# Last feed-forward: one closed-form row norm, shorter rounding, a norm on ScalarE, and transposes that nobody reads

## The edit

Three helpers of the feed-forward change and three groups of TensorE transposes are added. For the input rows the two norms become one: the second factor follows from the first variance v, as 1/sqrt(v(1+1e-5)+1e-10), so that statistics, moments, ScalarE's two small operations and the normalisation run once for each tile. Rounding loses the clip at -128 (input rows), and both clips (hidden rows). The hidden rows of tile 1 are normed by ScalarE, in two halves, with a scale and a shift for each row. `keep_running` issues transposes of the identity into PSUM places whose content is not read: 32 ahead of the last `turn`, and 20 and 30 ahead of the turns of the hidden rows.

```diff
--- before.py
+++ after.py
@@ -76,6 +76,12 @@
         handle = self.ctx.enter_context(self.nc.semaphore(f"{self.stage}_{name}"))
         self.used.append(handle.num)
         return handle
+
+
+def keep_running(nc, c, place, count):
+
+    for _ in range(count):
+        nc.tensor.transpose(place, c["ident"][:], c["ident"][:])
 
 
 def clear_semaphores(nc, finished):
@@ -2329,6 +2335,9 @@
                     if s == len(SLOTS) + 1:
                         pe.wait_ge(loaded["wo"], 16)
                         rows_of_tile0(0)
+                    if s == NS - 1:
+                        pe.wait_ge(t_copied, 2 * s)
+                        keep_running(nc, c, t_ps[:, 0, 0:P], 32)
                     turn(s)
                     output(s)
                 rows_of_tile0(1)
@@ -2527,7 +2536,9 @@
         stats, mv = t.sb("stats", [P, QT, 4, 6]), t.sb("mv", [P, QT, 2])
         logvar, rstd = t.sb("logvar", [P, QT]), t.sb("rstd", [P, QT])
         peak, step, inv_step = t.sb("peak", [P, 1]), t.sb("step", [P, 1]), t.sb("inv_step", [P, 1])
-        scale, back = t.sb("scale", [P, 2, QT]), t.sb("back", [P, 1])
+        scale, back, eps_twice = t.sb("scale", [P, 2, QT]), t.sb("back", [P, 1]), t.sb("eps_twice", [P, 1])
+        shift = t.sb("shift", [P, 1])
+        shift_made, h_normed = t.sem("shift_made"), t.sem("h_normed")
         chain, moments_done, log_done, rstd_done = map(t.sem, ("chain", "moments_done", "log_done", "rstd_done"))
         rows_done, in_ready, in_turned, in_copied, y1_done, h_ready, gelu_done = map(
             t.sem, ("rows_done", "in_ready", "in_turned", "in_copied", "y1_done", "h_ready", "gelu_done"))
@@ -2548,19 +2559,24 @@
         @block.gpsimd
         def _(pool):
             nc.gpsimd.memset(back[:], -ROUND).then_inc(back_made, 1)
+            nc.gpsimd.memset(eps_twice[:], 1e-10).then_inc(back_made, 1)
 
         @block.scalar
         def _(act):
             def token_rstd(n):
-                q = slice(n // 2 % QT, n // 2 % QT + 1) if n < 2 * QT else slice(n % QT, n % QT + 1)
+                q = slice(n % QT, n % QT + 1)
                 act.wait_ge(moments_done, n + 1)
-                nc.scalar.activation(logvar[:, q], mv[:, q, 1], ACT.Ln, bias=c["eps5"][:]).then_inc(log_done, 1)
+                if n < QT:
+                    nc.scalar.activation(logvar[:, q], mv[:, q, 1], ACT.Ln, bias=eps_twice[:],
+                                         scale=1.0 + 1e-5).then_inc(log_done, 1)
+                else:
+                    nc.scalar.activation(logvar[:, q], mv[:, q, 1], ACT.Ln, bias=c["eps5"][:]).then_inc(log_done, 1)
                 act.wait_ge(log_done, n + 1)
                 nc.scalar.activation(rstd[:, q], logvar[:, q], ACT.Exp, scale=-0.5).then_inc(rstd_done, 1)
 
+            act.wait_ge(back_made, 2)
             for q in range(QT):
-                token_rstd(2 * q)
-                token_rstd(2 * q + 1)
+                token_rstd(q)
                 act.wait_ge(in_turned, q + 1)
                 nc.scalar.activation(aT1[:, :, q * P:(q + 1) * P], turned[:, q, 0:HC, :], ACT.Copy).then_inc(in_copied, 1)
             for q in range(QT):
@@ -2570,8 +2586,12 @@
                     nc.scalar.activation(h[:, q, cols], h[:, q, cols], ACT.Gelu).then_inc(gelu_done, 1)
             nc.scalar.preload_act_table_set("natural_log_exp_and_others")
             for q in range(QT):
-                token_rstd(2 * QT + q)
-            act.wait_ge(back_made, 1)
+                token_rstd(QT + q)
+            act.wait_ge(shift_made, 1)
+            for half in range(2):
+                cols = slice(half * HALF, (half + 1) * HALF)
+                nc.scalar.activation(h[:, 1, cols], h[:, 1, cols], ACT.Identity, scale=rstd[:, 1:2],
+                                     bias=shift[:]).then_inc(h_normed, 1)
             for q in range(QT):
                 for half in range(2):
                     n, cols = 2 * q + half, slice(half * HALF, (half + 1) * HALF)
@@ -2602,6 +2622,10 @@
                                                 w1q[:, k, n * CH:(n + 1) * CH], start=(k == 0), stop=(k == HC - 1))
                     last.then_inc(y1_done, 1)
             pe.wait_ge(h_ready, 8)
+            keep_running(nc, c, y_ps[:, 0, 0:P], 20)
+            pe.wait_ge(moments_done, 2 * QT)
+            keep_running(nc, c, y_ps[:, 0, 0:P], 30)
+            pe.wait_ge(rounded, 1)
             for q in range(QT):
                 for half in range(2):
                     n = 2 * q + half
@@ -2655,15 +2679,13 @@
                 if q == 1:
                     dve.wait_ge(rows_done, 1)
                 then_wait(nc.vector.tensor_tensor(x[:, q, :], x[:, q, :], rows_ps[:, q, :], ALU.add))
-                for n, source in enumerate((x, xn)):
-                    statistics(source[:, q, :], q, 0)
-                    moments(q, 1)
-                    normalise(source[:, q, :], xn[:, q, :], q, 2 * q + n)
+                statistics(x[:, q, :], q, 0)
+                moments(q, 1)
+                normalise(x[:, q, :], xn[:, q, :], q, q)
                 src = xn[:, q, :]
                 find_steps(src, scale[:, 0, q:q + 1], wmean[:, 0:1])
                 then_wait(nc.vector.tensor_scalar(src, src, inv_step[:], ROUND, ALU.mult, ALU.add))
-                then_wait(nc.vector.tensor_scalar(src, src, ROUND, 127.0, ALU.subtract, ALU.min))
-                nc.vector.tensor_scalar(inq[:, q, :], src, -128.0, None, ALU.max).then_inc(in_ready, 1)
+                nc.vector.tensor_scalar(inq[:, q, :], src, ROUND, 127.0, ALU.subtract, ALU.min).then_inc(in_ready, 1)
 
             def hidden(q, n):
                 cols = slice(n * CH, (n + 1) * CH)
@@ -2676,12 +2698,18 @@
                 statistics(h[:, q, n * CH:(n + 1) * CH], q, n)
 
             def hidden_rounded(q):
-                normalise(h[:, q, :], h[:, q, :], q, 2 * QT + q)
+                if q == 0:
+                    normalise(h[:, 0, :], h[:, 0, :], 0, QT)
+                    dve.wait_ge(moments_done, 2 * QT)
+                    dve.wait_ge(rstd_done, 2 * QT)
+                    nc.vector.tensor_scalar(shift[:], mv[:, 1, 0:1], rstd[:, 1:2], -1.0, ALU.mult,
+                                            ALU.mult).then_inc(shift_made, 1)
+                else:
+                    dve.wait_ge(h_normed, 2)
                 find_steps(h[:, q, :], scale[:, 1, q:q + 1], wmean[:, 1:2])
                 for half in range(2):
                     src = h[:, q, half * HALF:(half + 1) * HALF]
-                    then_wait(nc.vector.tensor_scalar(src, src, inv_step[:], 127.0, ALU.mult, ALU.min))
-                    nc.vector.tensor_scalar(src, src, -128.0, ROUND, ALU.max, ALU.add).then_inc(rounded, 1)
+                    nc.vector.tensor_scalar(src, src, inv_step[:], ROUND, ALU.mult, ALU.add).then_inc(rounded, 1)
 
             rows_in(0)
             rows_in(1)
```

## What the kernel has to compute

```python
def _layernorm(x, axis=-1, eps=1e-05):
    m = jnp.mean(x, axis=axis, keepdims=True)
    v = jnp.var(x, axis=axis, keepdims=True)
    return (x - m) / jnp.sqrt(v + eps)

def _layer_norm(x):                      # EPS_LN = 1e-05
    mu = jnp.mean(x, axis=-1, keepdims=True)
    xc = x - mu
    var = jnp.mean(xc * xc, axis=-1, keepdims=True)
    return xc * jax.lax.rsqrt(var + EPS_LN)

def _activation_quant(x):                # EPS_ACT = 1e-05
    scale = 127.0 / jnp.clip(jnp.max(jnp.abs(x), axis=-1, keepdims=True), EPS_ACT)
    return jnp.clip(jnp.round(x * scale), -128, 127) / scale

def _bitlinear(x, w, b):
    xn = _layer_norm(x)
    xq = _activation_quant(xn)
    wq = _weight_quant(w)                # -1, 0 or 1, times one scale
    return jnp.einsum('bsd,fd->bsf', xq, wq) + b

h = _bitlinear(x, w1, b1)                # 512 -> 2048
h = jax.nn.gelu(h, approximate=False)
return _bitlinear(h, w2, b2)             # 2048 -> 512

x = x + _L1_attn_ref(_layernorm(x, axis=-1), ...)
x = x + _L1_ffn_ref(_layernorm(x, axis=-1), L1_ffn_w1, L1_ffn_b1, L1_ffn_w2, L1_ffn_b2)
```

## Where the time went without the edit

| what | us |
|---|---|
| time, median of 3 | 1849.16 (1847.26 to 1849.98) |
| the profiled execution: its time, its span | 1849.25, 1847.5 |
| last self-attention output (L2281) ends | 1791.76 |
| VectorE's first addition of the feed-forward | 1798.56 |
| second norm of row tile 0, from statistics to normed rows | 1801.44 to 1803.57 |
| second norm of row tile 1 | 1808.99 to 1811.12 |
| rounded rows of tile 1 are ready | 1813.75 |
| last statistics of the hidden rows are done | 1824.43 |
| last rounding of the hidden rows ends | 1838.53 |
| last matmul ends | 1844.30 |

### One profiled run, no edit

One profiled execution on the slowest core, in us unless ns is written; L12 is line 12 of the kernel. 1 busy time (PEld: TensorE's weight loads), 2 busy tenths in 40 slices (PEclk: granted clock), 3 DMA queues, 4 the chain that ended last, 5 costly groups with the idle time before them and its releaser, 6 DMA issues. The chain is left out here.

```text
span 1847.5 us, 32457 instructions
## 1 busy us (share of the span) xinstructions
PE 1689.1 (91%) x10402; PEld 1302.3 (70%) x10402; DVE 1175.7 (64%) x2760; ACT 1158.2 (63%) x2327; POOL 451.8 (24%) x335
## 2 busy tenths in 40 slices
PE   8689999999999999999998999979999999985665
PEld 6368888888888888888884856467777777542332
DVE  3557766777767777766741431467777767528977
ACT  4468888888878888888870421126666666526824
POOL 2111111111111111111100000024545555510920
PEclk9789999999999999999999999989999999985558
DMA  7000000000000000000025134042222222630000
GB/s 267 24 6 4 7 6 3 6 6 3 6 6 3 6 6 3 6 6 3 4 95 194 46 115 149 12 91 61 73 66 73 70 70 66 215 121 29 2 1 12
DMA packets 53778, 89.41 MB, mean 48 GB/s; under 512 B 9505, under 2 KB 19241, under 8 KB 52530
## 3 DMA queue, kind: packets, MB, share of 16 engines
q1 hardware_dynamic: 53106, 87.65, 15.5%
q10 hardware_dynamic: 576, 0.52, 0.1%
HBM read 60.88 MB, written 0.52 MB: 33 GB/s over the span
## 5 line engine op out<-in xcount | busy, mean ns | idle before, releaser
L438 PE MATMUL cross_pc_ps<-layer_ctx_hl,cross_pt_hi 128*128 128x512 f32 x1024 | 369.2, 400 | 1.5 <-DVE cross_pt_lo L598 1.4
L660 POOL TENSOR_TENSOR cross_squares<-cross_squares 64x512 f32<-64x512 f32 x128 | 165.6, 1294 | 724.2 <-ACT cross_squares L503 724.2
L440 PE MATMUL cross_pc_ps<-layer_ctx_hl,cross_pt_lo 128*128 128x256 f32 x1024 | 286.3, 280 | 0.0
L613 DVE CUSTOM_DVE_ANT_0 cross_probs<-cross_s_ps,cross_rrms 128x512 f32<-128x512 f32 x256 | 166.7, 689 | 135.9 <-ACT cross_rrms L515 131.2
L598 DVE TENSOR_TENSOR cross_pt_lo<-cross_t_ps,cross_pt_hi 128x512 fp32r<-128x512 f32 x256 | 177.1, 692 | 100.5 <-ACT cross_pt_hi L535 93.4
L1952 DVE TENSOR_REDUCE cross_chunk_max<-cross_ps 128x1 f32<-128x512 f32 (+1 forms) x256 | 172.1, 685 | 86.5 <-PE cross_ps L1552 84.5
L438 PEld LDWEIGHTS cross_pc_ps<-layer_ctx_hl,cross_pt_hi 128*128 128x128 f32 x1024 | 192.3, 188 | 46.2 <-ACT cross_pt_hi L535 1.6
L535 ACT ACTIVATE cross_pt_hi<-cross_t_ps 128x512 fp32r<-128x512 f32 x256 | 151.9, 593 | 108.7 <-PE cross_t_ps L426 108.6
L1703 ACT ACTIVATE cross_probs<-cross_ps 128x512 f32<-128x512 f32 x256 | 145.5, 596 | 82.9 <-PE cross_ps L1582 76.1
L440 PEld LDWEIGHTS cross_pc_ps<-layer_ctx_hl,cross_pt_lo 128*128 128x128 f32 x1024 | 192.9, 188 | 4.1
L523 ACT ACTIVATE cross_probs<-cross_probs,cross_negmax 128x512 f32<-128x512 f32 x256 | 182.9, 715 | 2.1 <-DVE cross_rowsum L625 1.9
(11 more groups left out here) (398 smaller groups left out, 3502.7 us busy)
## 6 DMA issues: line engine op xcount, KB each, us to landing
cross_stacks<-cross_k_hi SPq DMA_DIRECT2D x256, 64.0 KB, 2.0
cross_stacks<-cross_k_lo SPq DMA_DIRECT2D x128, 64.0 KB, 2.0
queries_wq<-in_wq SPq DMA_DIRECT2D x4, 1024.0 KB, 8.8
queries_raw<-in_ctxT SPq DMA_DIRECT2D x4, 1024.0 KB, 8.0
queries_raw<-in_ctx SPq DMA_DIRECT2D x4, 1024.0 KB, 5.7
layer_rows_w<-in_wo SPq DMA_DIRECT2D x4, 1024.0 KB, 8.9
layer_wide_w<-in_wq_s SPq DMA_DIRECT2D x4, 1024.0 KB, 14.6
layer_rows_w<-in_wo_s SPq DMA_DIRECT2D x1, 4096.0 KB
```

The source lines that it names most:

```text
L438: nc.tensor.matmul(pc_ps[:, q, :], pt_hi[:, q, cols], ctx_hl[:, tile, :], start=(tile == 0), stop=False)
L440: last = nc.tensor.matmul(pc_ps[:, q, 0:CD], pt_lo[:, q, cols], ctx_hl[:, tile, 0:CD], start=False, stop=(tile == NT - 1))
L613: nc.vector.tensor_tensor_reduce(out=probs[:, q, ch * CH:(ch + 1) * CH], in0=s_ps[:, q, :], in1=rrms[:], scale=1.0, scalar=LOWEST, op0=ALU ...
L660: nc.gpsimd.tensor_tensor(squares[:, 0, :], squares[:, 0, :], squares[:, 1, :], ALU.add).then_inc(added, 1)
```

## Timing with the edit

| | kernel before | changed kernel |
|---|---|---|
| time, median (lowest to highest) | 1847.83 us (1845.90 to 1849.98), 6 runs | 1840.36 us (1839.12 to 1841.67), 6 runs |
| the profiled execution: its time, its span | 1849.25, 1847.5 | 1839.50, 1837.8 |

A forecast was written before the change was run, and what follows sets the result against it. The prediction took the last 65 us to be bounded almost wholly by VectorE, with TensorE at the two ends. Gains of 2.0 + 4.4 + 2.4 = 8.8 us gave 1840.4 us, between 1836.0 and 1844.8.

The forecast's parts named there:

- Last attention step: Before the feed-forward: early transposes delay the last turn about 1.6 us but speed the projection; net about 2 us, 0 to 4.
- Input rows: Feed-forward input tiles: VectorE loses 5.2 us of norm and clip work; 4.4 us counted, as tile 1 waits for TensorE.
- Hidden rows: Feed-forward hidden tiles: VectorE ready 3.8 us earlier, TensorE's tile 0 matmuls become the limit at about 3.5 us; 2.4 us counted.
- The strongest way to a slower kernel: Transposes raise no clock, delay last and hidden turns 2 us each; about 1853 us if input rows' clock drops; slower: 0.02.

## Review

### Why the prediction was right, and where its terms were off

The main cause of the gain is the shorter chain through the input rows of the last feed-forward. From VectorE's first addition to the first hidden statistics the kernel took 18.24 us before and 14.30 after, and with the second norm alone put back into the changed kernel it took 17.36: the closed form is worth 3.06 us there. The remaining 0.88 is the dropped clip's, 0.44 us for each tile: the kernel before with the transposes alone took 18.24 us, and it differs in this stretch from the one with the second norm put back only by that clip. The split holds for this order; the other order, clip put back and norm left out, was not run. The second cause is the 32 unread transposes ahead of the last attention turn. With the transposes alone added to the kernel before, the stretch ahead of the first addition went from 14.97 to 11.81 us. With all transposes taken out of the changed kernel it was 14.96. The hidden rows gave only 1.16 us. The three make 8.25 us in the profiled executions; the ratio of 0.9959 (0.9946 to 0.9972) over all runs is 5 to 10 us. The forecast was 8.8 us and 1840.4 us, in three terms; the measured median was 1840.36. That the two agree to 0.04 us is luck. The terms were off by +1.15, -0.46 and -1.24 us, which nearly cancel, and the forecast started from a median of 1849.16 us of three runs where six runs gave 1847.83: the medians are 7.5 us apart, not 8.8.

**Last attention step, forecast 2.0 us between 0 and 4: measured 3.15.** The mechanism held: the output projection was done at full clock, 1.98 in place of 3.78 us. The size was off because the transposes were forecast to run 6.8 us wholly at half clock and hold the last turn back by 1.6 us. In fact the clock rose from 0.50 to 1.00 at about 1786.4, while they were still running, so they took 5.83 us. The turn began 5.59 us after the attention's previous output matmuls ended, against 5.18 us before: held back by 0.41 us. From the start of the turn to VectorE's addition the way shrank from 9.79 to 6.23 us, and 3.56 less 0.41 is the gain. The forecast had read the later rise in the trace before, 9 us after steady work began at 1792.48, as the delay to expect; from the start of the transposes it was 4.4 us.

**Input rows, forecast 4.4 us: measured 3.94.** VectorE was spared a norm of 2.1 us and a clip of 0.44 us for each tile, as forecast (that makes 5.1 us; the forecast wrote 5.2, and the rounded rows of tile 1 were ready 5.18 us sooner), and as forecast not all of it came through, because TensorE's 16 matmuls of tile 0 (5.25 us) stood in front of the turn of tile 1. The loss was a little larger than forecast: of 5.2 us, 1.3 in place of 0.8. One thing the forecast did not see: matmuls at full clock would not by themselves have made the stretch shorter. In the changed kernel without transposes the 16 matmuls took 3.63 us, but VectorE had to wait 1.19 us for the projection of row tile 1, and the stretch took 14.34 us all the same.

**Hidden rows, forecast 2.4 us: measured 1.16. This is the step that failed.** The forecast was right that VectorE would be done much earlier (four clips of 0.69 and a norm of 1.34 us make 4.1 us, not the 3.8 it wrote; measured from the start of the norm, the last rounding ended about 4.2 us sooner) and that TensorE's matmuls for tile 0 would become the limit. It was wrong to take them at "about 3.5 us at a kept clock". The clock was not kept: the 50 late transposes ended at 1820.70, TensorE idled 1.60 us until the first bf16 half was ready, and at 1823.9 the granted clock fell from 1.00 to 0.50. The matmuls took 5.18 us, and the turns of tile 1, whose data had been ready for about 2 us, queued behind them. With the last group raised from 30 to 44 transposes, so that the idle 1.60 us were filled and nothing else was changed, the matmuls took 3.63 us and the stretch from the norm of the hidden rows to the last matmul 16.97 in place of 18.52 us. That would have been a gain of 2.7 us, close to the forecast term.

The granted clock in these traces is 0.50 or 1.00, and a value between (0.66 for 1826 to 1828) is of a stretch in which it switched: it was 0.50 up to 1827.25 and 1.00 from 1827.5 on. The Trainium skill, in "TensorE: Matmul & The Clock Gate", Part 1, says that the gate has only two levels, 1.2 and 2.4 GHz, and that the slow one is the default which activity lifts; this case agrees.

Two parts of the change turned out to be worth nothing where they stood. With the norm of hidden tile 1 put back on VectorE, that last stretch took 18.46 us against 18.52 with it on ScalarE: since TensorE was the limit, 1.34 us of VectorE were free. With the 50 late transposes left out it took 18.66 us: 0.14 us for 50 instructions, about the 0.13 us by which this stretch differed in a kernel with no work edited in it. The removed clips are enough for the whole gain, the late transposes being in place in both kernels compared: with the transposes alone added to the kernel before, the stretch stayed at 19.68 us, and with the clips gone too and the norm of hidden tile 1 on VectorE it took 18.46. Whether ScalarE's norm without the removed clips would have given as much was not run.

The strongest way to a slower kernel, transposes that raise no clock and hold up the turns, did not come: the clock rose during the first group, and only the turn after that group was held back, by 0.41 us.

### What to carry to other kernels

Filling TensorE's wait with unread work pays where the work behind the wait is TensorE's own and on the chain, and in this kernel only where the filling reached up to that work: 30 transposes that stopped 1.60 us short bought 0.14 us together with 20 others, and 14 more bought 1.55. When an engine's work is cut, ask which engine ends the stage afterwards, and cost that engine's work at the clock it will have had, not at the best one. A whole-kernel time with an untouched part that wanders by 5 us cannot rank changes of 1 to 3 us; stages cut at marks in the trace can, since here they repeated within 0.05 us, the last one within 0.13.

### What the runs showed of the hardware that was not expected

- The clock can fall after an idle stretch is over, when work has already resumed. In the changed kernel TensorE idled from 1820.70 to 1822.30 at clock 1.00, worked through 16 turns at 1.00, and the clock fell to 0.50 only at 1823.9, ahead of the matmuls of 1824.16. In the input rows likewise: TensorE idled for 0.41 and 0.69 us around the turn, the clock fell at about 1800.0, and the 16 matmuls from 1800.12 on took 5.25 us. It is not always so: in the kernel before, the clock fell at about 1825.4, in the midst of 11.38 us of idling.
- With no transposes at all the clock stayed at 1.00 during the same 16 matmuls (3.63 us), although 0.69 us of idling stood in front of them there as well; in that kernel TensorE went from the projection to the turn without the 0.41 us between. The clock had also risen later there, 4.2 us ahead of these matmuls against 13.7 in the changed kernel. Why one clock fell and the other did not was not taken further.
- Two opposite waits of TensorE and VectorE gave the input rows the same length, 14.30 and 14.34 us, so an unchanged stage time did not mean an unchanged stage.
- The load of ScalarE's table ahead of the first Gelu took 1.28 us, from 1806.25 to 1807.53, and the Gelu began at 1807.54. The Trainium skill, in "ScalarE: Activation LUTs", section "What ACT_TABLE_LOAD costs", gives about 1283 ns for the load, which agrees, and about 1380 ns of draining on top for every switch, which this trace does not have: the copy ahead of the load ended at 1806.23. The measured 1.28 us is what counts here.
